# Scatter of token rows in a gated attention and expert block: groups of six indirect DMAs, each tied to VectorE's split of one more shared tile

**Profile.** One profiled execution on the slowest core, in us unless ns is written; L12 is line 12 of the kernel. 1 busy time (PEld: TensorE's weight loads), 2 busy tenths in 40 slices (PEclk: granted clock), 3 DMA queues, 4 the chain that ended last, 5 costly groups with the idle time before them and its releaser, 6 DMA issues. The chain is left out here.

```text
span 739.9 us, 19130 instructions
## 1 busy us (share of the span) xinstructions
PE 610.0 (82%) x6150; PEld 504.5 (68%) x6150; DVE 489.2 (66%) x1324; ACT 398.0 (54%) x1009; POOL 264.7 (36%) x293
## 2 busy tenths in 40 slices
PE   0679978898899989899874997897988999988960
PEld 0347766777677777777754784686867788767850
DVE  3757866776788878788977674365564656474636
ACT  2358767786787878788835431143523434343420
POOL 5303332323333333334540068511454361653320
PEclk9899999999999999999995898998999999999995
DMA  8332555655545455553013032122333433342118
GB/s 218 95 94 65 162 154 165 172 143 148 144 117 138 123 139 139 134 164 88 23 38 135 1 129 84 44 72 85 97 128 118 151 113 93 107 124 69 45 55 298
DMA packets 87625, 85.35 MB, mean 115 GB/s; under 512 B 17879, under 2 KB 81365, under 8 KB 87454
## 3 DMA queue, kind: packets, MB, share of 16 engines
q1 hardware_dynamic: 79710, 71.89, 34.1%
q0 software_dynamic: 2976, 8.16, 3.0%
q10 hardware_dynamic: 4896, 4.76, 2.5%
HBM read 55.43 MB, written 29.36 MB: 115 GB/s over the span
## 5 line engine op out<-in xcount | busy, mean ns | idle before, releaser
L884 PE MATMUL ps<-ident,probs 112*125 112x112 f32 x768 | 196.4, 282 | 20.0 <-POOL probs L488 19.4
L884 PEld LDWEIGHTS ps<-ident,probs 112*125 112x125 f32 x768 | 142.3, 192 | 42.9 <-issue 31.2
L669 ACT ACTIVATE probs<-probs,negmax 112x375 f32<-112x375 f32 x256 | 154.4, 605 | 20.9 <-DVE negmax L1175 20.7
L1033 PE MATMUL ps<-w,arena 128*128 128x256 f16 x1152 | 140.5, 278 | 23.0 <-DVE arena L1326 22.8
L722 ACT ACTIVATE arena<-ps,b 128x256 f32<-128x256 f32 x192 | 78.2, 475 | 148.0 <-PE ps L1022 148.0
L1175 DVE CUSTOM_DVE_ANT_0 probs<-ps,neg 112x375 f32<-112x375 f32 x256 | 137.1, 541 | 20.2 <-PE ps L884 7.7
L1033 PEld LDWEIGHTS ps<-w,arena 128*128 128x128 f16 x1152 | 110.4, 100 | 49.1 <-DVE arena L1326 35.1
L1182 DVE TENSOR_TENSOR arena<-ps,gpT 125x336 f32<-125x336 f32 x192 | 96.9, 505 | 47.0 <-PE ps L884 46.6
L488 POOL TENSOR_TENSOR probs<-probs,gp_in 112x375 f32<-112x375 f32 x64 | 58.8, 919 | 110.4 <-ACT probs L669 109.9
L1022 PE MATMUL ps<-probs,w 128*128 128x256 f16 x816 | 91.9, 273 | 0.0
L871 PE MATMUL ps<-kst,arena 112*128 112x375 f16 x256 | 84.7, 331 | 2.3 <-DVEq L1162 1.3
(11 more groups left out here) (171 smaller groups left out, 843.9 us busy)
## 6 DMA issues: line engine op xcount, KB each, us to landing
k_scratch<-kT SPq DMA_DIRECT2D x96, 93.8 KB
kst<-k_scratch SPq DMA_DIRECT2D x64, 140.6 KB, 3.0
w1s<-in_L_ffn_ew_dram SPq DMA_DIRECT2D x8, 1024.0 KB
w2s<-in_L_ffn_ew_dram SPq DMA_DIRECT2D x8, 1024.0 KB, 5.5
x_sent<-y_sb SPq DMA_DIRECT2D x14, 516.0 KB, 7.4
ctx_in<-in_ctx_dram SPq DMA_DIRECT2D x16, 375.0 KB
probs<-x_sent ACTq DMA_DIRECT2D x18, 258.0 KB
arena<-y_back SPq DMA_DIRECT2D x7, 512.0 KB, 6.2
```

The lines of the kernel that those rows point to most:

```text
L669: act.activation(probs[:, n % PROBS], probs[:, n % PROBS], ACT.Exp, bias=negmax[:, p, n:n + 1], scale=-1.0, accum_out=rowsum[:, p, ORDER[n ...
L884: mm = pe.transpose(ps[0:KP, PT[n % 2], c * S:(c + 1) * S], probs[:, n % PROBS, c * KP:(c + 1) * KP], ident[0:S, 0:S])
L1033: mm = pe.matmul(ps[:, 4 + a, 0:D], hid[:, u, f, a * P:(a + 1) * P], w2[:, p, w, f], start=(f == 0 and j == 0), stop=(f == NF - 1 and j == 2))
```

**Starting point.**

- median of three executions: 757.56 us
- lowest, highest: 737.63, 762.82 us
- profiled execution: 741.79 us, span 739.9 us
- TensorE busy in the span: 610.0 us (82%)
- VectorE, ScalarE, GpSimd busy: 66%, 54%, 36%
- the 28 scatter DMAs on GpSimd: 32.9 us busy, 51.3 us of idle before them

**Task.**

```python
var = jnp.mean(jnp.square(hidden_states), axis=-1, keepdims=True)
normed = hidden_states * jax.lax.rsqrt(var + 1e-08) * norm_weight
shared = jnp.maximum(normed @ sw1 + sb1, 0.0) @ sw2 + sb2
flat = normed.reshape(-1, d)
probs = jax.nn.sigmoid(flat @ router_w.T)
scores, idx = jax.lax.top_k(probs, TOPK)
w = scores / (jnp.sum(scores, axis=-1, keepdims=True) + 1e-06)
...
h = jnp.maximum(jnp.einsum('td,edh->teh', flat, ew1) + eb1[None, :, :], 0.0)
eo = jnp.einsum('teh,eho->teo', h, ew2) + eb2[None, :, :]
routed = jnp.einsum('teo,te->to', eo, comb)
return shared + routed.reshape(b, s, -1)
```

**Change tried.** Before the first DMA of every third row tile, that is before each group of six DMAs, GpSimd waits until one more shared tile has been split by VectorE. The five groups (6, 6, 6, 6 and 4 DMAs) wait for h_split of 4, 8, 12, 16 and 20. The wait for 20 that follows the scatter stays where it was.

```diff
+GROUP = 3
 ...
             pool.wait_ge(slot_made, 1)
             pool.wait_ge(z_done, 16 * ZEROS)
             for i in range(NT):
+                if i % GROUP == 0:
+                    pool.wait_ge(h_split, NF // 2 * (i // GROUP + 1))
                 for j in range(2):
                     pool.indirect_dma_start(x_sent[:, :], bass.IndirectOffsetOnAxis(ap=slots[:, j, i:i + 1], axis=0),
                                             xpair[:, i], None).then_inc(scattered, 16)
             pool.wait_ge(h_split, NF // 2 * (ST - 2))
             split_down(1, 1)
```

**After the run.** The edit cost 0.76% of the run time.

The changed kernel takes 746.17 us as the median of 42 executions (738.13 us the fastest); in as many, the kernel before takes 744.64 us. The ratio of the changed kernel to the one before is 1.0076, 95% interval 1.0052 to 1.01: 0.8% slower. The two medians lie only 0.2% apart because they count every execution, while the ratio leaves out those more than 1.5% above the fastest of the same kernel, 23 of the 42 before and 11 of the 42 after. The profiled execution took 741.79 us, span 739.9 us.

The account below looks back on a forecast made before the run. TensorE's chain, held up by scatter traffic, was taken to set the pace in the shared tiles. 2 us gained, less up to 2, plus trimmed long executions, put the time some 9 us under the median: 749 us, between 734 and 763.

Parts of the forecast that it names:

- What bounds the stretch: Shared tiles before the expert loop: TensorE's chain sets the pace; scatter traffic makes tiles 3 and 4 about 11.5 us longer.
- The first eighteen of the 28 scatter DMAs go out when they did: Shared tile 3: eighteenth DMA issued at 451.68, after most of the stall; of 7.9 us lost perhaps 2 come back.
- Tile 4 keeps its loss or hands it to tile 5: Shared tile 4: its 3.5 us loss may only move to tile 5.
- The last four DMAs cost GpSimd 5 us: Before the first expert's down-weight split: token tile load moves from 483.7 to about 489, tile lands near 496; costs 0 to 2 us.
- The kernel lands some 9 us under the median of before: Whole kernel: executions before spread over 25 us (737.63 to 762.82); if long ones are such stalls grown, pacing trims them.
- the bad case: First token tile's fetch misses its place; the expert loop starts some 10 us late, nothing is recovered: 774 us.

**Why the prediction was wrong.**

The main cause of the measured loss of 0.8% (ratio 1.0076) is that the change delays GpSimd's split of the first expert's down weights (four casts and four subtractions). It had begun at the end of shared tile 4 and was over but for its last pair when VectorE began its own split of shared tile 5 (the tiles are numbered 0 to 6); now it begins inside tile 5 and runs beside VectorE's split. Three of VectorE's four casts then take 1.37 us instead of 0.42, TensorE has to wait and drops to half its clock (0.50, the level of 1.2 GHz), and tile 5 takes 17.5 us instead of 11.0. With that split put ahead of the last four DMAs and all pacing kept, tile 5 took 11.1 us and the kernel 0.9994 of the kernel before (interval 0.9962 to 1.0026). With the split alone made late and no pacing at all, the kernel took 1.0091 of the kernel before (1.0044 to 1.0138). Removed, the cause takes the loss with it; alone, it makes a loss of that size.

The steps of the prediction, one by one:

- **What bounds the stretch** (TensorE's chain, held up in tiles 3 and 4 by scatter traffic): right as to the traffic. With a hole in the scatter beside tile 3 that tile took 12.7 us instead of 19.0, and with thirteen of the sixteen DMAs behind the hole issued in it, and the other three just before, tile 4 took 28.4 us instead of 14.6. Moving the 1 MB weight load behind the scatter left tile 3 at 17.7 us. That it is the engines' supply of work that the traffic holds up is not shown.
- **The first eighteen of the 28 scatter DMAs go out when they did, so tile 3 gives back little, perhaps 2 us:** right about the eighteen, but the term was too large. Tile 3 took 19.1 us, nothing came back. The eighteenth was not issued after most of the stall: with the nineteenth held back until 460.03, the traffic of the first eighteen ran at 132 GB/s up to 452, and TensorE and ScalarE took up their work only at 452.86 and 452.99.
- **Tile 4 keeps its loss or hands it to tile 5:** it gave back 1.5 us (14.6 to 13.1 us). What the scatter may have handed to tile 5 is some 1.1 us: by so much ScalarE began later there, at about the time at which the traffic of the last four DMAs ended. Issued later inside tile 5, from 481.13 on, the four left it at 11.1 us.
- **The last four DMAs cost GpSimd 5 us, which matters only through the first token tile (the first 256 scattered rows, read back), 0 to 2 us:** this is the step that failed. The token tile was in time: its load was issued at 487.14, and TensorE turned it without a pause at 498.96. The delay was right in size (the split began 1.7 us into tile 5, where it had begun 3.3 us before it), but it was priced only by who waits for the split to end. Nothing on the path waited for its end; what it ran beside was the cost, 6.5 us of tile 5. The 6.5 us fit three parts: VectorE's four pairs took 8.07 us instead of 5.36, 2.7 us more; they began about 1.1 us later, as ScalarE did; and the tile's last 30 products, which ran at half clock, took 6.13 instead of 3.45 us, another 2.7 us. With the late split alone the clock stayed at 1.00, and tile 5 took 14.7 us.
- **The kernel lands some 9 us under the median of before, as pacing trims long executions:** wrong as a base. The median of 757.56 us came from three executions; in 42 the kernel before takes 744.64 us. The time of 746.17 us lies near the 749 forecast, but for this reason, which is luck, and not for a gain. Whether pacing trims long executions was not tested. The 774 us of the bad case do not follow from its own terms either: 10 us on the median of 757.56 make 768.

The sum forecast 2 us gained less up to 2; by tiles it was 1.5 gained and 6.5 lost, 5.0 us lost, near the 0.8% of the ratio (5.6 us of some 740). The Trainium skill has the rule of this collision in the page "SBUF — State Buffer", section "Who interferes with whom": VectorE and GpSimd share one pair of ports, held exclusively for a whole instruction, and casts on VectorE can take it. The trace agrees with that: the casts of 1.37 or 1.38 us end 0.3 us after the GpSimd subtraction that began before them.

The single profiled executions do not show the loss in their spans, 739.9 us both. From the turning of the first token tile to the end the kernel before took 244.3 us (from 495.57) and the changed one 240.9 us (from 498.96). That stretch came in two lengths, and both came with and without pacing: about 240 us also with the last four DMAs not held back (paced, 240.2) and with the weight load moved (unpaced, 240.2); about 245 us also with the split put first (paced, 245.4), with the split late (unpaced, 245.6) and with the hole in the scatter (244.5). Why there are two stays open, with one profiled execution of each kernel. So only the times over many executions carry the comparison.

**What to carry to other kernels.**

A wait that paces one job of an in-order queue also delays every job behind it, and the delayed job must be priced by what it will run beside, not only by who waits for its end. When work is spread out on GpSimd, look first at where VectorE's casts are, and put GpSimd's own arithmetic ahead of the paced transfers; here that took the loss away, though even then the pacing gained nothing that could be measured (0.9994). A pacing point only helps if it acts before the stretch that suffers: here the waits first bit after the eighteenth of 28 DMAs, when tile 3 had already been held up.

**What the runs showed of the hardware.**

- VectorE's 128x512 cast from fp32 to fp16 took 0.43 us alone and 1.37 us beside GpSimd's subtraction, and GpSimd's subtraction 1.15 us alone and 1.48 us beside VectorE's split: both sides lose.
- Scatter DMAs from GpSimd's queue held up engines that read and write none of their data. With a block of sixteen, thirteen of them issued in one tile, at 66 GB/s and a DMA share of 0.19 over the tile, ScalarE stood still for up to 10.37 us at a time and the tile took 28.4 us, where quiet ones took 11. What it is in this traffic that holds the engines was not isolated.
- Not every scatter DMA costs: four issued in the last 7 us of tile 5 cost nothing (11.1 us), while a block of ten from the end of tile 3 on into tile 4 left tile 4 8 us longer than a quiet one (19.4 us). Number and place were not varied apart.
